# Reciprocal roots of four LayerNorms as a power on GpSimd, and layer 0's convolution outputs in X's order

**Profiler page.** How to read it: one execution, slowest core, us unless ns; L and a number is a source line. 1 busy time by engine, 2 the same in 40 slices (tenths; PEclk the granted TensorE clock), 3 DMA queues, 4 the chain that set the end, 5 groups by cost and what they waited for, 6 DMA issues and landing times.

```text
span 571.1 us, 9237 instructions
## 1 busy us (share of the span) xinstructions
PE 534.5 (94%) x3538; PEld 473.5 (83%) x3538; DVE 338.6 (59%) x843; ACT 228.5 (40%) x485; POOL 158.3 (28%) x122
## 2 busy tenths in 40 slices
PE   3999999999999999989879967999989999999996
PEld 2699999966999999757767656899776888888896
DVE  5946763565467635784568892045758555555563
ACT  1660003445400034574675558801665222223312
POOL 2407675400077707237132365010110000000000
PEclk9999999999999999979978988999999999999999
DMA  8100003000000033020000000000000000000002
GB/s 308 42 15 2 1 13 128 1 1 0 1 2 1 1 111 104 9 73 2 0 1 2 0 0 2 2 1 0 1 2 0 1 1 1 1 1 1 1 2 75
DMA packets 9052, 12.99 MB, mean 23 GB/s; under 512 B 2689, under 2 KB 6913, under 8 KB 8753
## 3 DMA queue, kind: packets, MB, share of 16 engines
q1 hardware_dynamic: 7248, 11.48, 6.0%
q10 hardware_dynamic: 1696, 0.72, 0.4%
q0 software_dynamic: 64, 0.20, 0.1%
HBM read 11.35 MB, written 1.05 MB: 22 GB/s over the span
## 4 chain that ended last, share of the span: by engine, by line
PE 87%; DVE 6%; ACT 4%; issue 1%; DMA 1%; ACTq 0%; SPq 0%; DVEq 0%
PE bank L605 19%; PE bank L958 10%; PE bank L697 7%; PE bank L699 7%; PE bank L698 7%; PE bank L568 4%; PE bank L574 3%; PE bank L668 3%; PE bank L898 3%; PE bank L642 3%; PE bank L932 3%; PE bank L552 2%; PE bank L618 2%; DVE X_tm L1616 2%; PE bank L593 2%; PE bank L682 1%
## 5 line engine op out<-in xcount | busy, mean ns | idle before, releaser
L432 POOL TENSOR_TENSOR ring<-band,pw 128x640 f32<-128x640 f32 x54 | 84.6, 1592 | 110.0 <-PE bank L605 93.1
L605 PE MATMUL bank<-ring,G 128*128 128x128 f32 x960 | 107.5, 275 | 0.0
L605 PEld LDWEIGHTS bank<-ring,G 128*128 128x128 f32 x960 | 107.4, 192 | 0.0
L1259 ACT ACTIVATE sil<-bank,b 128x512 f32<-128x512 f32 x64 | 43.6, 688 | 84.5 <-PE bank L699 84.4
L1733 DVE SCALAR_TENSOR_TENSOR act<-bank,b,sil 128x512 f32<-128x512 f32 x64 | 47.5, 750 | 33.9 <-ACT sil L1259 33.9
L432 DVE TENSOR_TENSOR ring<-band,pw 128x640 f32<-128x640 f32 x42 | 58.1, 1416 | 12.5 <-PE bank L605 12.5
L958 PEld LDWEIGHTS bank<-W,act 128*128 128x128 f32 x512 | 60.8, 192 | 2.6 <-issue 0.5
L958 PE MATMUL bank<-W,act 128*128 128x128 f32 x512 | 61.0, 275 | 0.0
L697 PE MATMUL bank<-xl,W1h 128*128 128x512 f32 x128 | 53.1, 415 | 0.0
L1743 DVE SCALAR_TENSOR_TENSOR X_tm<-bank,routing,X_tm 128x128 f32<-128x128 f32 x128 | 36.0, 344 | 28.0 <-PE bank L958 28.0
L698 PE MATMUL bank<-xh,W1l 128*128 128x512 f32 x128 | 50.6, 395 | 0.0
(11 more groups left out here) (230 smaller groups left out, 982.4 us busy)
## 6 DMA issues: line engine op xcount, KB each, us to landing
W1r<-in_W SPq DMA_DIRECT2D x8, 256.0 KB, 2.7
band<-in_band SPq DMA_DIRECT2D x4, 480.0 KB, 7.9
band<-in_band SPq DMA_DIRECT2D x1, 1920.0 KB, 7.4
W<-in_W SPq DMA_DIRECT2D x1, 1024.0 KB, 4.9
out<-fin SPq DMA_DIRECT2D x4, 256.0 KB, 2.2
x_in<-in_x SPq DMA_DIRECT2D x2, 256.0 KB, 3.8
x_in<-in_x ACTq DMA_DIRECT2D x2, 256.0 KB, 4.4
betw<-in_betw SPq DMA_DIRECT2D x1, 512.0 KB, 3.6
```

The source lines that it names most:

```text
L432: return eng.tensor_tensor(ring[:, (layer * NG + g) % RING].rearrange("p k (c w) -> p k c w", c=GC), band[:, g].unsqueeze(2).to_broadcast( ...
L605: ins = pe.matmul(p[:, i * P:(i + 1) * P], G[:, g, kh * B:kh * B + P], ring[:, (layer * NG + g) % RING, kh], start=(kh == 0), stop=(kh == ...
L1259: empties(act.activation(sil[:, n % 2, f], ps(key)[:], ACT.Silu, bias=b1[:, e, f:f + 1]), key)
```

**Old kernel.**

| what | value |
|---|---|
| time, median of 3 | 572.0 us (571.7 to 572.57) |
| the profiled execution's own time | 572.88 us |
| its span in the trace | 571.1 us |
| TensorE (PE) busy | 534.5 us, 94% |
| VectorE (DVE) busy | 338.6 us, 59% |
| ScalarE (ACT) busy | 228.5 us, 40% |
| GpSimd (POOL) busy | 158.3 us, 28% |
| TensorE's idle time before the turns of LayerNorm tiles (L682) | 14.6 us, 14.5 of it until ScalarE's normalised tiles (L1088) |

**Reference program.**

```python
x = x + L0_conv(_gn(x))              # 8 images, 128 channels, 16 x 16
x = x + L1_conv(x)
t = _to_tokens(x)                    # (8, 256, 128)
t = t + _L2_attn_ref(_ln_t(t))       # LayerNorm 0
t = t + _L2_ffn_ref(_ln_t(t))        # LayerNorm 1
t = t + _L3_attn_ref(_ln_t(t))       # LayerNorm 2
t = t + _L3_ffn_ref(_ln_t(t))        # LayerNorm 3

def _ln_t(v, eps=1e-05):
    m = jnp.mean(v, axis=-1, keepdims=True)
    s = jnp.var(v, axis=-1, keepdims=True)
    return (v - m) / jnp.sqrt(s + eps)

# end of each convolution block (8 images b, 256 places n)
out = out[:, :, :-1] / (out[:, :, -1:] + EPS)
y = _conv(out.reshape(B, -1, H, W), w_proj)   # layer 0: y * inv + shift
```

**Change tried.** The square root of ScalarE (`std`) and the reciprocal of VectorE are replaced by an addition and a power of -0.5 on GpSimd (`rstd`), placed in GpSimd's list between its other work; the low halves of LayerNorms 1 and 2 now stand behind all four roots of their LayerNorm. ScalarE's loads of the root's table go. In layer 0 the copy to `oT` writes the places with the image innermost, the four projections come after the last turn and take all eight images each, and their addition to `X` runs over neighbouring columns. The first products of layer 1 wait for one projection's addition each instead of all four.

```diff
-        keys += [("OT", layer, B - 2), ("Y", layer, 0), ("OT", layer, B - 1)]
         if layer == 0:
-            keys += [("Y", layer, s) for s in range(1, NS)]
+            keys += [("OT", layer, B - 2), ("OT", layer, B - 1)]
+            keys += [("Y", layer, s) for s in range(NS)]
             keys += [("fold",)]
+        else:
+            keys += [("OT", layer, B - 2), ("Y", layer, 0), ("OT", layer, B - 1)]
...
+            def rstd(stage, s):
+
+                tiles = slice(TPS * s, TPS * s + TPS)
+                pool.wait_ge(ln_var, stage * NS + s + 1)
+                pool.tensor_scalar(sd[:, tiles], mv[:, tiles, 1], 1e-5, None, ALU.add).then_inc(ln_shifted, 1)
+                pool.wait_ge(ln_shifted, stage * NS + s + 1)
+                pool.tensor_tensor(rs[:, tiles], sd[:, tiles], neg_half[:].to_broadcast([P, TPS]), ALU.pow).then_inc(ln_rstd, 1)
...
+            for s in range(NS):
+                rstd(0, s)
             pool.wait_ge(dma["late"], 32)
             split(Weh, Wel, We).then_inc(split_We, 1)
...
+            for s in range(NS):
+                rstd(1, s)
+            for s in range(NS):
+                low_half(1, s)
+
+            def add_up(s):
...
-            low_half(2)
+
+            add_up(0)
+            add_up(1)
+            rstd(2, 0)
+            rstd(2, 1)
+            add_up(2)
+            add_up(3)
+            rstd(2, 2)
+            rstd(2, 3)
+            for s in range(NS):
+                low_half(2, s)
...
-            low_half(3)
+            rstd(3, 0)
+            rstd(3, 1)
+            low_half(3, 0)
+            rstd(3, 2)
+            low_half(3, 1)
+            rstd(3, 3)
+            low_half(3, 2)
+            low_half(3, 3)
...
-                wait(pe, emptied(("OT", layer, 2 * s)))
-                wait(pe, emptied(("OT", layer, 2 * s + 1)))
+                for b in range(B) if layer == 0 else (2 * s, 2 * s + 1):
+                    wait(pe, emptied(("OT", layer, b)))
                 for i in range(2):
                     ins = pe.matmul(p[:], wproj[layer][:, i], oT[:, i, s * SEG:(s + 1) * SEG], start=(i == 0), stop=(i == 1))
                 fills(ins, key)
...
-                else:
-                    for s in range(NS):
-                        wait(pe, emptied(("Y", 0, s)))
 
                 for w in range(WW):
                     key = ("S", layer, w)
                     p = bank_for(key)
+                    if layer == 1:
+                        wait(pe, emptied(("Y", 0, w // TPS)))
                     fills(pe.matmul(p[:, 0:CH * P], src[:, w * P:(w + 1) * P], wqkv[layer][:], start=True, stop=True), key)
...
                 turn_out(B - 2)
-                project(layer, 0)
+                if layer == 1:
+                    project(layer, 0)
                 turn_out(B - 1)
...
-            for s in range(1, NS):
+            for s in range(NS):
                 project(0, s)
...
-                        empties(copy(oT[:, :, (b - 2) * SP:(b - 1) * SP], ps(key)[:].rearrange("p (s n) -> p s n", s=2)), key)
+                        if layer == 0:
+                            dst = oT.rearrange("p s (n b) -> p s n b", b=B)[:, :, :, b - 2]
+                        else:
+                            dst = oT[:, :, (b - 2) * SP:(b - 1) * SP]
+                        empties(copy(dst, ps(key)[:].rearrange("p (s n) -> p s n", s=2)), key)
 
             act.wait_ge(eps_set, 2)
-
-            def std(stage, s):
-                act.wait_ge(ln_var, stage * NS + s + 1)
-                act.activation(sd[:, TPS * s:TPS * s + TPS], mv[:, TPS * s:TPS * s + TPS, 1], ACT.Sqrt,
-                               bias=eps5[:]).then_inc(ln_std, 1)
...
-            load_table(ACT.Sqrt)
+            load_table(ACT.Exp)
             turned_stream(0)
-            std(0, 0)
             turned_stream(1)
             turned_stream(2)
             normalise(0, 0)
-            std(0, 1)
             turned_stream(3)
 
             turned(0, 0)
-            std(0, 2)
-            std(0, 3)
-            load_table(ACT.Exp)
             for s in range(NS):
...
-                if b == B:
-                    load_table(ACT.Sqrt)
-                    std(1, 0)
-
-            std(1, 1)
+
             normalise(1, 0)
             turned(1, 0)
-            std(1, 2)
             turned(1, 1)
             normalise(1, 2)
-            std(1, 3)
-            load_table(ACT.Exp)
             turned(1, 2)
...
-            load_table(ACT.Sqrt)
             act.wait_ge(weighted, 1)
             weigh_experts(0)
             turned_weights(0)
@@ -1202,15 +1223,10 @@
             weigh_experts(2)
...
             weigh_experts(3, range(TPS // 2))
-            std(2, 0)
-            std(2, 1)
             weigh_experts(3, range(TPS // 2, TPS))
             normalise(2, 0)
             turned(2, 0)
             turned(2, 1)
-            std(2, 2)
-            std(2, 3)
-            load_table(ACT.Exp)
             normalise(2, 2)
             for t in range(NT):
...
-            load_table(ACT.Sqrt)
+            load_table(ACT.Silu)
 
             def turned_out3(s):
                 key = ("OT3", s)
...
             turned_out3(0)
             turned_out3(1)
-            std(3, 0)
             normalise(3, 0)
             turned_out3(2)
             turned(3, 0)
-            std(3, 1)
             turned_out3(3)
             turned(3, 1)
-            std(3, 2)
-            load_table(ACT.Silu)
 
             steps = expert_steps()
             for n, (e, s) in enumerate(steps):
                 if n == 1:
-                    std(3, 3)
-                    load_table(ACT.Silu)
                     normalise(3, 2)
...
-                xs = X.rearrange("p (t b) -> p b t", b=B)[:, 2 * s:2 * s + 2]
-                y = ps(key)[:].rearrange("p (b t) -> p b t", b=2)
                 if layer == 0:
-                    empties(dve.scalar_tensor_tensor(out=xs, in0=y, scalar=bns[:, 2:3], in1=xs, op0=ALU.mult, op1=ALU.add), key)
+                    xs = X[:, s * SEG:(s + 1) * SEG]
+                    empties(dve.scalar_tensor_tensor(out=xs, in0=ps(key)[:], scalar=bns[:, 2:3], in1=xs, op0=ALU.mult, op1=ALU.add), key)
                 else:
+                    xs = X.rearrange("p (t b) -> p b t", b=B)[:, 2 * s:2 * s + 2]
+                    y = ps(key)[:].rearrange("p (b t) -> p b t", b=2)
                     empties(dve.tensor_tensor(xs, y, xs, ALU.add), key)
...
-                dve.wait_ge(ln_std, stage * NS + s + 1)
-                settle(dve.reciprocal(rs[:, tiles], sd[:, tiles]))
+                dve.wait_ge(ln_rstd, stage * NS + s + 1)
                 if s % 2 == 0:
                     dve.scalar_tensor_tensor(out=shift_of[:, tiles], in0=mv[:, tiles, 0], scalar=-1.0, in1=rs[:, tiles],
                                              op0=ALU.mult, op1=ALU.mult).then_inc(ln_scaled, 1)
```

More of the change, by code:

```diff
@@ L279, in build @@
         eps15 = sb("eps15", [P, 1])
+        neg_half = sb("neg_half", [P, 1])
         unused = sb("unused", [P, 1])
@@ L337, in build @@
         ln_var = sem("ln_var")
-        ln_std = sem("ln_std")
+        ln_rstd = sem("ln_rstd")
+        ln_shifted = sem("ln_var_shifted")
         ln_scaled = sem("ln_scaled")
@@ L458, in _ @@
             pool.memset(eps15[:], EPS_LIN).then_inc(eps_set, 1)
+            pool.memset(neg_half[:], -0.5).then_inc(eps_set, 1)
+            pool.wait_ge(eps_set, 3)
             pool.memset(G[:, :, 0:2 * B], 0.0).then_inc(pads_zeroed, 1)
@@ L505, in _, with low_half @@
             pool.memset(V3[:, :, P:P + 1], 1.0).then_inc(ones_set, 1)
-            def low_half(stage):
-                for s in range(NS):
[L510 to L514, removed]
+            def low_half(stage, s):
+                wait(pool, emptied(("LT", stage, s)))
+                t = slice(s * SEG, (s + 1) * SEG)
+                pool.tensor_tensor(xl[:, t], xnT[:, t], xh[:, t].bitcast(F32), ALU.subtract).then_inc(split_x, 1)
             for s in range(NS):
+                rstd(1, s)
+            for s in range(NS):
+                low_half(1, s)
+            def add_up(s):
                 for i in range(TPS):
```

**After the run.** The edit cost 0.92% of the run time.

The changed kernel took 579.62 us (median of 4 executions, 576.51 to 585.78) against 572.29 us for the kernel before on the same chip: ratio 1.0092, 95% interval 1.005 to 1.0133. It is slower. The profiled execution took 579.27 us, its span is 577.1 us (before 571.1 us). TensorE's busy time hardly moved (535.5 us against 534.5 us), so the 6 us are waits and lower clock, and they must be looked for stage by stage.

What follows compares the result with a forecast made beforehand. TensorE is busy for 94% of the span, so only its idle places or moved waits can change the time. Four terms, 0.7 - 0.6 - 0 - 2.9 = -2.8 us, give 569.2 us, range 567.0 to 571.8 us.

Steps and rivals of the forecast that it cites:

- Layer 0: Layer 0 to layer 1: a 0.98 us TensorE wait goes, an estimated 1.7 us of new idle time comes; loss 0.7 us.
- LayerNorms 0 and 1: Square root leaves ScalarE; the 0.93 us shift beside GpSimd's subtraction gets short, as subtractions move behind all four roots; gain 0.6 us.
- LayerNorm 2: Low halves move behind the last root, near 341.4 us; key features needing them move into time gained at ScalarE's tiles; nothing counted.
- LayerNorm 3: Without two 1.28 us table loads and the loads back, normalised tiles come about 3 us sooner; gain 2.9 us.
- The other side as named: Power slow on GpSimd, 1 us more per root: LayerNorm 3's gain halves, LayerNorm 2's low halves slip 2 us; 573 us.

**Why the prediction was wrong.**

The forecast was 569.2 us, faster by 2.8 us; measured were 579.62 us against 572.29 us. The kernel became slower because the change rearranged the engines' lists around the roots and the projections, and at three places TensorE had to wait longer: this cost 3.9 us at LayerNorm 1, 3.3 us at LayerNorm 2 and 3.0 us at the end of layer 0 (1.7 us of them a lower clock behind the waits), against 2.1 us won at LayerNorm 3. With those three places put right and the roots still a power on GpSimd, the kernel took 0.9943 of the time before (interval 0.9918 to 0.9969): with the places put right, moving the roots is a gain. The power's length, 1.04 us, is a second cause: a cheap operation of 0.20 us in its place, with all places as changed, gave back 4.1 us by the trace (ratio to the kernel before 0.9987, interval 0.9950 to 1.0024). So with either of the two taken away alone, no loss is left that is clear of noise. At LayerNorm 1 they overlap, so their shares there can't be split cleanly.

**Layer 0: forecast a loss of 0.7 us, measured 3.0 us.** The wait was right: with every projection waiting for all eight turned outputs, TensorE stood idle for 0.74 and 1.26 us, 2.0 us against the 1.7 us forecast. One term was mis-sized and one was missing. ScalarE's copy of a turned output was priced at 0.60 us, its time with neighbouring columns; written with the image innermost, 32 bytes apart, it took 1.11 us (1.09 to 1.14 us, eight copies). The Trainium skill, "SBUF — State Buffer", section "Door 1: The DMA port swizzle", says that consecutive accesses to one line of 16 bytes run at full bandwidth and that each access that crosses to a new line pays a penalty; the trace agrees, 1.11 us against 0.60 us. The missing term is the clock: 0.7 us after TensorE had resumed, its granted clock fell from 1.00 to 0.50 (1.2 GHz) and stayed there for 3.4 us, where it had stayed at 1.00 in the kernel before, and the 16 projection products took 8.80 us. In one execution where the clock stayed at 1.00 they took 7.11 us, and the loss was 1.3 us, of which 1.0 us is idle time (2.0 us less the 0.98 us that the new order saved). The other 1.7 us are the lower clock, which not every execution pays. With layer 0's part alone put back, its stretch was 3.0 us shorter.

**LayerNorms 0 and 1: forecast a gain of 0.6 us, measured a loss of 3.9 us at LayerNorm 1 beside gains of 0.2 and 0.3 us ahead of it.** This is the step that failed most. It said that the subtractions on GpSimd (the low halves) would no longer hold up VectorE once they stood behind all four roots. The shift that they had held up did fall from 0.93 to 0.16 us. But behind the last root they start at the moment at which VectorE normalises the last group, as the end of that root releases both. Four normalisations took 3.99 us instead of 1.11 us, and TensorE waited 3.28 us for them. With the subtractions held back until that normalisation was over, it took 1.12 us and the stretch was 2.9 us shorter. The Trainium skill, "SBUF — State Buffer", section "SBUF: two separate sides", says that VectorE and GpSimd share a pair of ports, which VectorE's instruction needs when it runs in a mode with two ports or has two inputs in SBUF, and that whichever starts first holds the pair for the whole instruction while the other fully blocks. Whether the normalisation runs in such a mode no run shows; the trace agrees with the lock: three of the four normalisations each started 0.04 to 0.05 us behind a subtraction of 1.26 us, ended 0.08 us behind it and so took 1.29 to 1.30 us, and the fourth, behind the last subtraction, took 0.33 us.

**LayerNorm 2: forecast no change, measured a loss of 3.3 us.** Foreseen was that the key features (TensorE's split products of the turned tokens) wait for low halves that now stand behind the last root, and that the turns of the last tiles queue behind the key features. The step that failed is that the key features would move into time gained at ScalarE's normalised tiles, which a table load and two roots less were to bring sooner. Hardly any time was gained: these tiles were ready 11.84 us after the first turn of this LayerNorm, against 12.11 us before, and ScalarE stood idle for 5.94 us ahead of them, waiting for VectorE's shift. And the low halves came later than forecast. The last root was expected near 341.4 us with a first turn at 333.58 us, 7.8 us later (in the kernel before it had ended at 342.64 us); in the changed kernel it ended 11.5 us after the first turn (349.96 against 338.46 us). VectorE's normalisation of the second group met GpSimd's additions and took 5.20 us, where it had taken 3.06 us, and each root cost 1.04 us; no run takes this meeting away by itself. With two low halves moved ahead of the last roots the stretch was 2.6 us shorter, and with the cheap operation, the places as changed, 0.7 us.

**LayerNorm 3: forecast a gain of 2.9 us, measured 2.1 us.** The mechanism was right: without ScalarE's table loads TensorE's wait of 3.25 us for ScalarE's tiles fell to 0.23 us. The condition that addition and power on GpSimd cost no more than the root and its reciprocal did not hold: they took 0.23 and 1.04 us where these had taken 0.30 and 0.17 us. With the cheap operation in the power's place the part to the end was 0.8 us shorter, which is the missing gain.

**The other side as named** was a slow power, 1 us more for each root, with 573 us. The root with its reciprocal had taken 0.47 us and addition and power took 1.27 us, 0.8 us more, and the cost on the path, 4.1 us, is close to the 3.8 us that this way added to the forecast. That closeness is in part luck: 2.6 of the 4.1 us lay at LayerNorm 1, where the prediction priced no slow root. What it did not see are the collision at LayerNorm 1 and the clock at layer 0.

**What to carry to other kernels.**

When a short step moves to an engine that does long background work, list what stands right behind it there and which engine waits for the same event: that work will start together with the consumer, and GpSimd's elementwise work can hold up an instruction of VectorE for its whole length (a normalisation took 1.30 us instead of 0.34 us here). Keep work that another engine needs soon (here the low halves) ahead of waits for events that come late. And where idle time of TensorE is removed at one place by giving up filler at another, price the new idle time with TensorE's slower clock behind it as well (1.7 us here, in three profiles of four).

**What the runs showed of the hardware.**

- A power over 128x4 elements took 1.04 us on GpSimd in all 16 places (1.027 to 1.047 us), a multiplication of the same shape 0.20 us.
- ScalarE's copy of 128x512 values from PSUM took 0.60 us into neighbouring columns and 1.09 to 1.14 us into columns 32 bytes apart; VectorE's addition of 128x512 values to `X` took 1.15 us at that spacing and 0.75 us over neighbouring columns.
- GpSimd held up VectorE for whole instructions: four normalisations of 128x128 from SBUF to SBUF took 1.11 us alone, 3.99 us beside three subtractions of 128x512, and 5.20 us beside additions of 128x512, while the subtractions took 1.26 us each against 1.27 us alone. Not all of VectorE's work was held up: additions of 128x128 with one input from PSUM took 0.33 to 0.34 us each beside two of GpSimd's additions of 128x512, and as much behind them.
- TensorE's clock did not come down in every execution after the same idle time: behind waits of 0.74 and 1.26 us it stood at 0.50 for 3.4 us in three profiles, where the projections took 8.80 us, and at 1.00 in one, where they took 7.11 us.
